# Rotary attention of a small decoder: scores made a second time with the keys on the partitions, the negated row maxima added by the tensor engine, and no probabilities turned

## The chip, the cores and the metric

One Trainium2 chip, one program on all 8 of its cores, each core with its own batch element. The metric is the device time in microseconds of the slowest core. Names of engines as in the profile: PE is the tensor engine's matmul, PEld its weight load, DVE the vector engine, ACT the scalar engine, POOL GpSimd, SP the engine that issues most transfers.

## The reference, cut to what matters

A two-layer decoder on x of shape (8, 128, 128) in float32: a Taylor attention, a differential cross attention, a mixture of experts, then the rotary attention that this change touches, a gated cross attention and six local attention and feed-forward layers. The rotary attention has 16 heads of 8 dimensions and no mask:

```python
def _L1_attn_ref(x, w_qkv, w_out, b_out):
    H = 16; hd = D // H; scale = hd ** (-0.5)
    qkv = jnp.einsum('bsd,ed->bse', x, w_qkv)
    qkv = qkv.reshape(B, S, 3, H, hd).transpose(2, 0, 3, 1, 4)
    q, k, v = (qkv[0], qkv[1], qkv[2])
    q = _apply_rope(q, cos, sin); k = _apply_rope(k, cos, sin)
    scores = jnp.einsum('bhqd,bhkd->bhqk', q, k) * scale
    attn = jax.nn.softmax(scores, axis=-1)
    out = jnp.einsum('bhqk,bhkd->bhqd', attn, v)
    out = out.transpose(0, 2, 1, 3).reshape(B, S, D)
    return jnp.einsum('bsd,ed->bse', out, w_out) + b_out

x = x + _L1_attn_ref(_layernorm(x, axis=-1), L1_attn_w_qkv, L1_attn_w_out, L1_attn_b_out)
```

## The kernel before, in words

Everything stays in SBUF, and each engine has its instructions in an order written out by hand; semaphores tie the engines together. A stage begins when the one before it has added its result to `x` (`x_ready`), so the stages follow one another: whatever a stage takes more or less, the stages behind it start later or earlier.

The rotary attention is class `Rope`, with the helper `SoftmaxHeads` (`at`). Its 16 heads are worked in NG = 4 groups of G = 4 heads. After the projections, the rotation (L1084 to L1090) and two transposes (L1017), the queries of all heads stand in `rope_qT` (128 dimensions of all heads on the partitions, 128 tokens). The keys are written once per head into `kz` (in the trace `taylor_own_queries`), with zeros in the rows of the other heads, so that one product with the whole `qT` gives the scores of one head. DVE writes the key groups 0 and 1, POOL the groups 2 and 3 (L1002).

Per group, before the change:

- PE makes the scores of four heads in one product of 512 columns, queries on the partitions (L252), in one of four PSUM banks.
- DVE takes the row maxima (`dve_max`, L257) and writes scores less maxima to SBUF (`dve_less_max`, L265).
- ACT takes the exponential (L272).
- PE turns the four 128 x 128 blocks (`pe_turn`, L280), ACT copies them from PSUM to SBUF (`act_store`, L288), and PE multiplies them with the values (`pe_values`, L294), 9 columns a head, the ninth being the row sum.

PE issues the four score products first, and then, group after group, the turn of group g and the values of group g-1. Behind the last values stand three products that keep PE busy (`keep_clock`, L158), the division by the row sums (L1101, L1103), a transpose (L1044), its copy (L1069), the output projection (L1048) and the addition to `x` (L1107). The gated cross attention follows; its addition to `x` is L1224.

A float32 matmul appears in the trace as two weight loads and two matmul records; a float32 transpose appears as one of each. So 16 products of `pe_values` are 32 records, and 16 transposes are 16.

Of the kernel before, what the change touches and what calls it, by code (L numbers as in the profile page):

```python
# [16 lines left out]
P = 128  # L17
B, S, D = 8, 128, 128
H = 16
G = 4  # L20
NG = H // G
BANK = 512
# [22 lines left out]
VWS = HD_S + 1  # L45
# [58 lines left out]
def heads(ap, n):  # L104
    return ap.rearrange("p (h e) -> p h e", h=n)
# [119 lines left out]
class SoftmaxHeads:  # L225

    SCORE_BANKS, TURN_BANKS = (4, 5, 0, 1), (2, 3)
    RING = len(SCORE_BANKS)

    def __init__(self, core, name):
        self.core, self.nc, self.scale = core, core.nc, float(HD_S) ** -0.5
        self.mx = [core.sb(f"{name}_row_max{i}", [P, G]) for i in range(self.RING)]
        self.dif = [core.sb(f"{name}_less_max{i}", [P, BANK]) for i in range(2)]
        sems = ("scores_ready", "max_done", "dif_done", "exp_done", "turned", "probT_done", "values_done")
        (self.scores_ready, self.max_done, self.dif_done, self.exp_done, self.turned, self.probT_done,  # L240
         self.values_done) = (core.sem(f"{name}_{n}") for n in sems)

    def scores(self, u):
        return self.core.bank[self.SCORE_BANKS[u % self.RING]]

    def turn(self, u):
        return self.core.bank[self.TURN_BANKS[u % 2]]

    def pe_scores(self, pe, u, queries, keys):
        if u >= self.RING:  # L250
            pe.wait_ge(self.dif_done, u - self.RING + 1)
        self.nc.tensor.matmul(self.scores(u)[:, :], queries, keys, start=True, stop=True).then_inc(  # L252
            self.scores_ready, 1)

    def dve_max(self, dve, u):
        dve.wait_ge(self.scores_ready, u + 1)
        self.nc.vector.tensor_reduce(self.mx[u % self.RING][:, :], heads(self.scores(u)[:, :], G), AX,  # L257
                                     ALU.max).then_inc(self.max_done, 1)

    def dve_less_max(self, dve, u):  # L260
        i = u % 2
        if u >= 2:
            dve.wait_ge(self.exp_done, u - 1)
        dve.wait_ge(self.max_done, u + 1)
        self.nc.vector.tensor_tensor(heads(self.dif[i][:, :], G), heads(self.scores(u)[:, :], G),  # L265
                                     along(self.mx[u % self.RING][:, :], S), ALU.subtract).then_inc(self.dif_done, 1)

    def act_exp(self, act, u):
        act.wait_ge(self.dif_done, u + 1)
        if u >= NG:  # L270
            act.wait_ge(self.turned, u - NG + 1)
        self.nc.scalar.activation(self.core.prob[u % NG][:, :], self.dif[u % 2][:, :], ACT.Exp,  # L272
                                  scale=self.scale).then_inc(self.exp_done, 1)

    def pe_turn(self, pe, u):
        pe.wait_ge(self.exp_done, u + 1)
        if u >= 2:
            pe.wait_ge(self.probT_done, u - 1)
        for j in range(G):
            last = self.nc.tensor.transpose(self.turn(u)[:, j * S:(j + 1) * S],  # L280
                                            self.core.prob[u % NG][:, j * S:(j + 1) * S], self.core.table("ident"))
        last.then_inc(self.turned, 1)

    def act_store(self, act, u):
        act.wait_ge(self.turned, u + 1)
        if u >= NG:
            act.wait_ge(self.values_done, u - NG + 1)
        self.nc.scalar.copy(self.core.probT[u % NG][:, :], self.turn(u)[:, :]).then_inc(self.probT_done, 1)  # L288

    def pe_values(self, pe, u, out, first_head):  # L290

        pe.wait_ge(self.probT_done, u + 1)
        for j in range(G):
            last = self.nc.tensor.matmul(out[:, j * VWS:(j + 1) * VWS], self.core.probT[u % NG][:, j * S:(j + 1) * S],  # L294
                                         self.core.vs[:, first_head + j, :], start=True, stop=True)
        last.then_inc(self.values_done, 1)

# [127 lines left out]
class Taylor:  # L425
# [6 lines left out]
    def __init__(self, core, ln, context, at):  # L432
        self.core, self.nc, self.ln, self.context = core, core.nc, ln, context
        self.CH = H * HD_A // P
        self.w = core.sb("w_taylor", [P, WT_N])
        self.kT = core.sb("taylor_kT", [P, self.CH, S])
        self.qz = core.sb("taylor_own_queries", [P, H, S])
        self.sq = at.dif
        self.rz = core.sb("taylor_rz", [P, 2, NG, G])

        self.w_in = {n: core.sem(f"taylor_w_in_{n}") for n in "kvo"}
        names = ("qk_proj", "v_proj", "k_stored", "qz_ready", "v_stored", "scores_ready", "squared", "masked",
                 "out_ready", "sums_ready", "y_ready", "y_turned", "yT_stored", "o_ready")
        (self.qk_proj, self.v_proj, self.k_stored, self.qz_ready, self.v_stored, self.scores_ready,
         self.squared, self.masked, self.out_ready, self.sums_ready, self.y_ready, self.y_turned,
         self.yT_stored, self.o_ready) = (core.sem(f"taylor_{n}") for n in names)
        self.scores = [core.bank[4], core.bank[5]]
        self.out = [core.bank[6], core.bank[7]]
        self.half = [core.bank[2], core.bank[3]]

        self.TURNS = [(0, 4, 1), (4, 2, 2), (6, 2, 3)]
        self.ybank = [core.bank[2], core.bank[3], core.bank[4]]
# [181 lines left out]
class Diff:  # L634
# [7 lines left out]
    def __init__(self, core, ln, context, at):  # L642
        self.core, self.nc, self.ln, self.context = core, core.nc, ln, context
        self.UNITS, self.SCALE = MAPS * NG, float(HD_S) ** -0.5
        self.qT = core.sb("diff_qT", [P, MAPS, S])
        self.z = core.sb("diff_row_sums", [P, MAPS, H])
        self.rz2, self.mixed = core.sb("diff_rz2", [P, H]), core.sb("diff_mix_weight", [P, H])
        self.rz1 = core.sb("diff_rz1", [P, H])

        self.prob, self.mix = [core.prob[0:2], core.prob[2:4]], at.dif  # L650
        shape = [P, H, HD_S]
        self.o, self.sqr, self.oN = (core.sb(f"diff_{n}", shape) for n in ("o", "squares", "o_norm"))
        self.red, self.std = core.sb("diff_head_sums", [P, H]), core.sb("diff_head_std", [P, 2, H])
        self.oT, self.eps = core.sb("diff_oT", [P, S]), core.sb("diff_eps", [P, 1])
        core.fills.append((self.eps[:, :], LN_EPS))
        names = ("q_proj", "q_stored", "scores_ready", "nb_ready", "exp_done", "mix_ready", "turned",
                 "probT_done", "values_done", "chain", "ve_ready", "std_ready", "oN_ready", "oT_ready", "oT_stored",
                 "y_ready")


        (self.q_proj, self.q_stored, self.scores_ready, self.nb_ready, self.exp_done,
         self.mix_ready, self.turned, self.probT_done, self.values_done, self.chain, self.ve_ready,
         self.std_ready, self.oN_ready, self.oT_ready, self.oT_stored, self.y_ready) = (
             core.sem(f"diff_{n}") for n in names)
        self.scores = [core.bank[i] for i in (4, 5, 0, 7)]
        self.ring = len(self.scores)
        self.mx, self.nb = ([core.sb(f"diff_{n}{i}", [P, G]) for i in range(self.ring)]
                            for n in ("row_max", "exp_bias"))
        self.turn = [core.bank[i] for i in at.TURN_BANKS]
        self.out = core.bank[6]  # L670

    def gpsimd(self, pool):
# [292 lines left out]
class Rope:  # L965
# [39 lines left out]
    def tensor(self, pe):  # L1005
# [17 lines left out]
        def scores(g):  # L1023
# [3 lines left out]
                pe.wait_ge(self.kz_late_ready, g - self.DVE_KEYS + 1)  # L1027
            at.pe_scores(pe, g, self.qT[:, :], self.kz[:, g * G:(g + 1) * G, :])

        def values(g):  # L1030
            if g == 0:
                pe.wait_ge(self.v_stored, 1)
            at.pe_values(pe, g, self.out[:, g * G * VWS:], g * G)

        for g in range(NG):
            scores(g)
        for g in range(NG):
            at.pe_turn(pe, g)
            if g >= 1:
                values(g - 1)  # L1040
        values(NG - 1)
        core.keep_clock(5, 3)
        pe.wait_ge(self.o_ready, 2)
        nc.tensor.transpose(core.bank[0][:, 2 * S:3 * S], self.on[:, :, :].rearrange("p h e -> p (h e)"),  # L1044
# [6 lines left out]
    def scalar(self, act):  # L1051
# [10 lines left out]
        nc.scalar.copy(self.kT[:, :], core.bank[7][:, 0:S]).then_inc(self.k_stored, 1)  # L1062
        for g in range(NG):
            at.act_exp(act, g)
            if g >= 1:
                at.act_store(act, g - 1)
        at.act_store(act, NG - 1)
        act.wait_ge(self.oT_ready, 1)
        nc.scalar.copy(self.oT[:, :], core.bank[0][:, 2 * S:3 * S]).then_inc(self.oT_stored, 1)  # L1069

    def vector(self, dve):
# [23 lines left out]
            self.own_keys(nc.vector, g, core.bank[7]).then_inc(self.kz_ready, 1)  # L1095
        for g in range(NG):
            at.dve_max(dve, g)
            at.dve_less_max(dve, g)
        dve.wait_ge(at.values_done, NG)
        o3 = heads(self.out[:, 0:H * VWS], H)  # L1100
        nc.vector.reciprocal(self.rz[:, :], o3[:, :, HD_S]).then_inc(self.o_ready, 1)  # L1101
# [997 lines left out]
```

## Time and profile before

| what | value |
|---|---|
| times of three runs, slowest core | 293.88, 294.06, 292.71 us; median 293.88 us |
| span of the profiled execution, slowest core (6) | 291.4 us; its page gives no time of its own beside the span |
| spans of the eight cores | 286.8 to 291.4 us |
| PE busy | 254.9 us (87%) |
| DVE busy | 193.0 us (66%) |
| ACT busy | 156.8 us (54%) |
| POOL busy | 101.9 us (35%) |
| the group loop on core 6, first score product to the division by the row sums | 73.66 to 83.49 us |

The span runs from the first to the last instruction of a core; the time of a run is measured around it, so it is a little longer. Shares of busy time are means over stages that have different limits. What a change in the rotary stage is worth has to be read in that stage.

### The profile page before, as it was taken

The numbers are of one execution on the slowest core, as the hardware profiler recorded it, in microseconds if no ns is written. First come the engines' busy times: TensorE is split into PE (matmuls) and PEld (weight loads), VectorE is DVE, ScalarE is ACT, GpSimd is POOL, SyncE is SP. The second block draws the span as 40 slices with busy tenths as digits, with TensorE's granted clock in tenths as the row PEclk, the third lists the DMA queues.
The fourth block names the chain that finished last, engine by engine and source line by source line (L and its number), as shares of the span: only waits on it lengthen the run. The fifth ranks groups of instructions, "written<-read, shape, count | busy, mean of one in ns | idle before, by whom it ended". The sixth has DMA issues, their size and how long they took to land.

```text
span 291.4 us, 4438 instructions; the slowest of 8 cores (286.8 to 291.4 us)
## 1 busy us (share of the span) xinstructions
PE 254.9 (87%) x1425; PEld 172.0 (59%) x1425; DVE 193.0 (66%) x520; ACT 156.8 (54%) x414; POOL 101.9 (35%) x143
## 2 busy tenths in 40 slices
PE   5996899898897788989889988988898988998895
PEld 2483365796464445765467636863586556664683
DVE  1556992224822489747985599649975798569863
ACT  2341893334422158634983488527863588248841
POOL 3047000000201079205940297008900593039500
PEclk9799997999977999999999999999999999999999
DMA  7999999103700000000000900072004500000000
GB/s 166 190 325 347 281 291 290 45 0 105 261 0 0 0 2 2 1 2 0 0 2 7 358 0 2 0 241 127 0 0 153 213 0 3 0 0 3 0 2 10
DMA packets 3623, 24.98 MB, mean 86 GB/s; under 512 B 656, under 2 KB 1296, under 8 KB 2192
## 3 DMA queue, kind: packets, MB, share of 16 engines
q1 hardware_dynamic: 3456, 24.44, 26.8%
q10 hardware_dynamic: 144, 0.26, 0.3%
q8 instruction: 12, 0.20, 0.3%
q14 instruction: 11, 0.09, 0.1%
HBM read 24.63 MB, written 0.07 MB: 85 GB/s over the span
## 4 chain that ended last, share of the span: by engine, by line
PE 41%; DVE 29%; issue 16%; POOL 6%; ACT 4%; DMA 1%; POOLq 0%; DVEq 0%
DVE diff_own_keys L1748 5%; PE banks L158 5%; PE banks L1474 4%; DVE diff_own_keys L1765 4%; PE banks L1574 3%; PE banks L1508 3%; PE banks L919 3%; DVE diff_own_keys L1756 3%; DVE diff_own_keys L1754 3%; PE banks L929 2%; DVE k_norm L1774 2%; DVE ssq L1732 2%; PE banks L1397 2%; PE banks L1492 2%; PE banks L1438 2%
## 5 line engine op out<-in xcount | busy, mean ns | idle before, releaser
L194 POOL TENSOR_TENSOR ln_rstd<-ln_var_eps,minus_half 128x1 f32<-128x1 f32 x12 | 6.6, 548 | 125.2 <-DVE ln_var_eps L190 125.2
L1651 ACT ACTIVATE prob<-banks,exp_bias,rn 128x128 f32<-128x128 f32 x96 | 36.1, 458 | 3.4 <-DVE exp_bias L1790 3.0
L158 PE MATMUL banks<-band_bf,ident_bf 128*128 128x512 bf16 x132 | 37.7, 414 | 0.0
L1438 PE MATMUL banks<-own_kT,qT 128*128 128x256 f32 x96 | 26.8, 395 | 3.1 <-ACT qT L1632 2.7
L1367 POOL TENSOR_TENSOR rn<-ssq_floor,minus_half 128x4 f32<-128x4 f32 x24 | 29.0, 1209 | 0.5
L1358 POOL TENSOR_TENSOR rn<-ssq_floor,minus_half 128x4 f32<-128x4 f32 x24 | 24.9, 1038 | 2.0
L1474 PE MATMUL banks<-v,probT 128*128 128x65 f32 x192 | 24.5, 271 | 0.8 <-ACT probT L1659 0.8
L1474 PEld LDWEIGHTS banks<-v,probT 128*128 128x128 f32 x192 | 23.8, 192 | 2.3 <-issue 1.9
L1438 PEld LDWEIGHTS banks<-own_kT,qT 128*128 128x128 f32 x96 | 16.3, 189 | 13.7 <-ACT qT L1632 8.2
L1341 POOL TENSOR_SCALAR ssq_floor<-ssq 128x8 f32<-128x8 f32 (+1 forms) x30 | 8.1, 270 | 37.2 <-DVE ssq L1737 34.8
L158 PEld LDWEIGHTS banks<-band_bf,ident_bf 128*128 128x128 bf16 x132 | 14.1, 109 | 11.4 <-issue 4.1
L1640 ACT COPY own_kT<-banks 64x256 f32<-64x256 f32 x48 | 17.7, 368 | 4.5 <-PE banks L1419 4.2
L1401 PE MATMUL banks<-w_local,xsT 128*128 128x512 f32 x40 | 19.1, 593 | 0.0
L1780 DVE TENSOR_REDUCE row_max<-banks 128x4 f32<-128x512 f32 (+1 forms) x30 | 17.3, 578 | 2.2 <-PE banks L1438 2.2
L1363 POOL TENSOR_TENSOR diff_own_keys<-diff_own_keys 128x256 f32<-128x256 f32 x24 | 18.7, 780 | 0.0
L153 ACT ACT_TABLE_LOAD x14 | 18.0, 1283 | 0.2
L1457 PE MATMUL banks<-tables,prob 128*128 128x128 f32 x96 | 15.0, 279 | 2.6 <-ACT prob L1651 2.6
L1748 DVE TENSOR_TENSOR diff_own_keys<-banks,rot 128x512 f32<-128x512 f32 x24 | 16.4, 682 | 0.1
L1774 DVE TENSOR_TENSOR k_norm<-diff_own_keys,rn 128x256 f32<-128x256 f32 x24 | 15.3, 639 | 0.6
L1419 PE MATMUL banks<-tables,k_norm 128*128 128x128 f32 x48 | 10.0, 290 | 4.8 <-DVE k_norm L1774 4.8
L1457 PEld LDWEIGHTS banks<-tables,prob 128*128 128x128 f32 x96 | 10.6, 144 | 5.7 <-DVE diff_own_keys L1756 4.8
L1410 PE MATMUL banks<-tables,diff_own_keys 128*128 128x128 f32 x48 | 9.9, 287 | 4.0 <-POOL diff_own_keys L1363 3.3
(253 smaller groups left out, 549.0 us busy)
## 6 DMA issues: line engine op xcount, KB each, us to landing
w_local<-in_w_local SPq DMA_DIRECT2D x4, 2585.5 KB, 22.3
moe_weights_in_out<-in_w_local SPq DMA_DIRECT2D x2, 2585.5 KB, 11.6
moe_weights_in_out<-in_moe_w SPq DMA_DIRECT2D x4, 1024.0 KB, 17.2
layer_vectors<-in_layer_vectors SPq DMA_DIRECT2D x1, 1152.0 KB, 23.8
w_taylor<-in_w_taylor SPq DMA_DIRECT2D x2, 512.0 KB, 8.1
w_cross<-in_w_cross SPq DMA_DIRECT2D x1, 514.0 KB, 24.2
w_diff<-in_w_diff SPq DMA_DIRECT2D x1, 384.0 KB, 7.1
vectors<-in_vectors SPq DMA_DIRECT2D x1, 324.5 KB, 10.8
```

The costliest lines, as they stand in the source:

```text
L153: self.nc.scalar.activation(self.table_scratch[:, n:n + 1], self.v[:, 0, VWF - 1:VWF], function)
L158: self.nc.tensor.matmul(self.bank[bank][:, :], self.identb[:, :], self.maskb[:, :], start=True, stop=True)
L1358: nc.gpsimd.tensor_tensor(self.rn[g][:, G:], self.ssc[i][:, G:], core.mhalf[:, 0:G], ALU.pow).then_inc(self.rn_ready, 1)
L1363: nc.gpsimd.tensor_tensor(self.sm[i][:, 0:G, :], self.t1[i][:, 0:G, :], self.t2[i][:, 0:G, :], ALU.add).then_inc(self.sm_ready, 1)
L1367: nc.gpsimd.tensor_tensor(self.rn[g][:, 0:G], self.ssc[i][:, 0:G], core.mhalf[:, 0:G], ALU.pow).then_inc(self.rn_ready, 1)
L1401: nc.tensor.matmul(bank[:, :], self.xsT[:, :], self.wl(l, "qkv")[:, k * BANK:(k + 1) * BANK], start=True, stop=True).then_inc(done, 1)
L1438: last = nc.tensor.matmul(self.scores[k][:, h * S:(h + 2) * S], self.qT[g % 2][:, c, :], self.kz[g % 2][:, c, :, :], start=False, stop=(h ...
L1457: last = nc.tensor.transpose(self.turned_p(k)[:, (h - first) * S:(h - first + 1) * S], core.prob[h // G][:, h % G * S:(h % G + 1) * S], ident)
L1474: last = nc.tensor.matmul(self.out[k][:, (h - first) * VWF:(h - first + 1) * VWF], core.probT[h // G][:, h % G * S:(h % G + 1) * S], core. ...
L1651: last = nc.scalar.activation(core.prob[g][:, h * S:(h + 1) * S], self.scores[k][:, j * S:(j + 1) * S], ACT.Exp, bias=self.nb[k % 2][:, j: ...
L1748: nc.vector.tensor_tensor(t1, ps, by_kind(rot[:, :, 0:HD_F]), ALU.mult)
L1774: nc.vector.tensor_tensor(self.kn[i][:, :, :], self.sm[i][:, G:, :], along(self.rn[g][:, G:], HD_F), ALU.mult).then_inc(self.kn_ready, 1)
```

## The change

The probabilities are no longer turned. PE makes the scores twice. The first product is as before (queries on the partitions), and DVE takes from it the row maxima, now with the sign turned in the same instruction. The second is made per head with the keys as the stationary operand and the queries as the moving one, so that keys stand on the partitions. Into the same PSUM columns PE then adds, for each head, a product whose stationary operand is the column of negated maxima spread over 128 columns (a broadcast view) and whose moving operand is the identity; that gives each query its negated maximum on every key's partition. ACT takes the exponential straight from PSUM and writes it where the values product reads it. The subtraction on DVE, the 16 transposes and the four copies on ACT are gone. The score banks shrink from four to two, and the second scores have three banks of their own. PE's order is written out anew. In the other stages only the name of a shared scratch buffer changes.

```diff
-    SCORE_BANKS, TURN_BANKS = (4, 5, 0, 1), (2, 3)
-    RING = len(SCORE_BANKS)
+    SCORE_BANKS, TURNED_BANKS = (4, 5), (3, 2, 1)
...
     def pe_scores(self, pe, u, queries, keys):
-        if u >= self.RING:
-            pe.wait_ge(self.dif_done, u - self.RING + 1)
+        if u >= 2:
+            pe.wait_ge(self.max_done, u - 1)
...
+    def pe_turned(self, pe, u, queries, keys):
+        if u >= 3:
+            pe.wait_ge(self.exp_done, u - 2)
+        for j in range(G):
+            self.nc.tensor.matmul(self.turned(u)[:, j * S:(j + 1) * S], keys[:, j, :], queries, start=(j == 0),
+                                  stop=False)
+        pe.wait_ge(self.max_done, u + 1)
+        for j in range(G):
+            last = self.nc.tensor.matmul(self.turned(u)[:, j * S:(j + 1) * S],
+                                         self.mx[u][:, j:j + 1].to_broadcast([P, S]), self.core.table("ident"),
+                                         start=False, stop=(j == G - 1))
+        last.then_inc(self.turned_ready, 1)
+
     def dve_max(self, dve, u):
         dve.wait_ge(self.scores_ready, u + 1)
-        self.nc.vector.tensor_reduce(self.mx[u % self.RING][:, :], heads(self.scores(u)[:, :], G), AX,
-                                     ALU.max).then_inc(self.max_done, 1)
-
-    def dve_less_max(self, dve, u):
...
+        self.nc.vector.tensor_reduce(self.mx[u][:, :], heads(self.scores(u)[:, :], G), AX, ALU.max,
+                                     negate=True).then_inc(self.max_done, 1)
 
     def act_exp(self, act, u):
-        act.wait_ge(self.dif_done, u + 1)
-        if u >= NG:
-            act.wait_ge(self.turned, u - NG + 1)
-        self.nc.scalar.activation(self.core.prob[u % NG][:, :], self.dif[u % 2][:, :], ACT.Exp,
+        act.wait_ge(self.turned_ready, u + 1)
+        self.nc.scalar.activation(self.core.probT[u][:, :], self.turned(u)[:, :], ACT.Exp,
                                   scale=self.scale).then_inc(self.exp_done, 1)
 
-    def pe_turn(self, pe, u):
...
-    def act_store(self, act, u):
...
+    def pe_values(self, pe, u, out, first_head):
+
         pe.wait_ge(self.exp_done, u + 1)
...
+        def turned(g):
+            if g == 1:
+                pe.wait_ge(self.v_stored, 1)
+            at.pe_turned(pe, g, self.qT[:, :], self.kz[:, g * G:(g + 1) * G, :])
...
-        for g in range(NG):
-            scores(g)
-        for g in range(NG):
-            at.pe_turn(pe, g)
-            if g >= 1:
-                values(g - 1)
-        values(NG - 1)
+        scores(0)
+        scores(1)
+        turned(0)
+        scores(2)
+        turned(1)
+        values(0)
+        scores(3)
+        turned(2)
+        values(1)
+        turned(3)
+        values(2)
+        values(3)
         core.keep_clock(5, 3)
...
         for g in range(NG):
             at.act_exp(act, g)
-            if g >= 1:
-                at.act_store(act, g - 1)
-        at.act_store(act, NG - 1)
...
         for g in range(NG):
             at.dve_max(dve, g)
-            at.dve_less_max(dve, g)
```

## Rows read from the trace of the kernel before

**Rows 1.** Span and mean granted TensorE clock of cores.
```profile
core 2: 290.4 us, clock 0.982
core 3: 290.5 us, clock 0.993
core 5: 289.6 us, clock 0.999
core 6: 291.4 us, clock 0.977
```

**Rows 2.** Chain that ended last, core 6: start, length, what.
```profile
74.48 2.04 POOL taylor_own_queries L1002 x2
76.52 10.48 issue
```

**Rows 3.** Timeline, core 6: start, length, engine, line, operation, [idle before, releaser].
```profile
73.66 4.04 PE L252 MATMUL banks<-taylor_own_queries,rope_qT 128*128 128x512 f32 x8 [0.88 <-DVE taylor_own_queries L1002]
...
74.79 0.69 DVE L257 TENSOR_REDUCE softmax_row_max<-banks 128x4 f32<-128x512 f32 x1 [0.69 <-PE banks L252]
75.52 0.69 DVE L265 TENSOR_TENSOR softmax_less_max<-banks,softmax_row_max 128x512 f32<-128x512 f32 x1
...
79.62 0.69 DVE L265 TENSOR_TENSOR softmax_less_max<-banks,softmax_row_max 128x512 f32<-128x512 f32 x1
...
79.79 0.63 PE L280 MATMUL banks<-tables,prob 128*128 128x128 f32 x4
...
80.26 0.96 PE L294 MATMUL banks<-v_small,probT 128*128 128x9 f32 x8
80.35 0.63 ACT L272 ACTIVATE prob<-softmax_less_max 128x512 f32<-128x512 f32 x1 [0.29 <-DVE softmax_less_max L265]
...
81.07 0.63 PE L280 MATMUL banks<-tables,prob 128*128 128x128 f32 x4
...
81.54 1.92 PE L294 MATMUL banks<-v_small,probT 128*128 128x9 f32 x16
81.74 0.59 ACT L288 COPY probT<-banks 128x512 f32<-128x512 f32 x1 [0.29 <-PE banks L280]
...
83.49 0.26 DVE L1101 RECIPROCAL rope_rz<-banks 128x16 f32<-128x16 f32 x1 [3.18 <-PE banks L294]
```

**Rows 4.** Timeline, core 6, expert stage: products of 128 columns with a weight load each.
```profile
62.40 1.06 PE L929 MATMUL banks<-moe_weights_in_out,moe_hT 128*128 128x128 f32 x8
...
63.30 1.06 PE L919 MATMUL banks<-xT,moe_weights_in_out 128*128 128x128 f32 x8
...
64.19 0.50 PE L929 MATMUL banks<-moe_weights_in_out,moe_hT 128*128 128x128 f32 x3
```

**Rows 5.** One line at a time: ns min/median/max, first and last start.
```profile
L929 PE MATMUL banks<-moe_weights_in_out,moe_hT x25: 275/275/275, 60.6 to 66.0; 128*128 128x128 f32 x25
L252 PE MATMUL banks<-taylor_own_queries,rope_qT x8: 592/592/697, 73.7 to 77.1; 128*128 128x512 f32 x8
L561 ACT ACTIVATE softmax_less_max<-banks x4: 597/597/597, 10.7 to 16.7; 128x512 f32<-128x512 f32 x4
```

**Rows 6.** Timeline, core 2: the last values at half clock.
```profile
79.92 3.49 PE L294 MATMUL banks<-v_small,probT 128*128 128x9 f32 x16
```

**Rows 7.** Busy time in stretches: length, PE (x) PEld (x) DVE (x) ACT (x) POOL (x), clock; core 6, then 5.
```profile
81.00:84.00 3.00, 3.00 (x25) 2.48 (x25) 0.47 (x2) 1.04 (x2) 0.00 (x0) 0.93 0.00 0
84.00:87.00 3.00, 3.00 (x10) 1.34 (x9) 0.99 (x5) 0.27 (x1) 0.00 (x0) 0.50 0.00 0
...
84.00:87.00 3.00, 2.16 (x10) 0.87 (x9) 0.97 (x6) 0.27 (x1) 0.63 (x2) 1.00 0.00 0
```

**Rows 8.** Division's and cross addition's starts, core 5 (first two), then core 6.
```profile
L1101 DVE RECIPROCAL rope_rz<-banks x1: 259/259/259, 83.4 to 83.4; 128x16 f32<-128x16 f32 x1
L1224 DVE SCALAR_TENSOR_TENSOR x<-cross_gated,x x1: 293/293/293, 96.6 to 96.6; 128x128 f32<-128x128 f32 x1
...
L1224 DVE SCALAR_TENSOR_TENSOR x<-cross_gated,x x1: 292/292/292, 98.4 to 98.4; 128x128 f32<-128x128 f32 x1
```

More of the change, by code:

```diff
@@ L225 @@
 class SoftmaxHeads:
-    SCORE_BANKS, TURN_BANKS = (4, 5, 0, 1), (2, 3)
-    RING = len(SCORE_BANKS)
+    SCORE_BANKS, TURNED_BANKS = (4, 5), (3, 2, 1)
     def __init__(self, core, name):
         self.core, self.nc, self.scale = core, core.nc, float(HD_S) ** -0.5
[L237 to L241, printed above, removed]
+        self.mx = [core.sb(f"{name}_minus_max{i}", [P, G]) for i in range(NG)]
+        self.scratch = [core.sb(f"{name}_scratch{i}", [P, BANK]) for i in range(2)]
+        sems = ("scores_ready", "max_done", "turned_ready", "exp_done", "values_done")
+        self.scores_ready, self.max_done, self.turned_ready, self.exp_done, self.values_done = (
+            core.sem(f"{name}_{n}") for n in sems)
@@ L243, in scores, with turned @@
     def scores(self, u):
-        return self.core.bank[self.SCORE_BANKS[u % self.RING]]
-    def turn(self, u):
-        return self.core.bank[self.TURN_BANKS[u % 2]]
+        return self.core.bank[self.SCORE_BANKS[u % 2]]
+    def turned(self, u):
+        return self.core.bank[self.TURNED_BANKS[u % 3]]
     def pe_scores(self, pe, u, queries, keys):
-        if u >= self.RING:
-            pe.wait_ge(self.dif_done, u - self.RING + 1)
+        if u >= 2:
+            pe.wait_ge(self.max_done, u - 1)
@@ L255, in dve_max @@
     def dve_max(self, dve, u):
         dve.wait_ge(self.scores_ready, u + 1)
-        self.nc.vector.tensor_reduce(self.mx[u % self.RING][:, :], heads(self.scores(u)[:, :], G), AX,
-                                     ALU.max).then_inc(self.max_done, 1)
-    def dve_less_max(self, dve, u):
[L261 to L266, printed above, removed]
+        self.nc.vector.tensor_reduce(self.mx[u][:, :], heads(self.scores(u)[:, :], G), AX, ALU.max,
+                                     negate=True).then_inc(self.max_done, 1)
@@ L276, in pe_turn @@
         pe.wait_ge(self.exp_done, u + 1)
-        if u >= 2:
-            pe.wait_ge(self.probT_done, u - 1)
         for j in range(G):
-            last = self.nc.tensor.transpose(self.turn(u)[:, j * S:(j + 1) * S],
-                                            self.core.prob[u % NG][:, j * S:(j + 1) * S], self.core.table("ident"))
-        last.then_inc(self.turned, 1)
-    def act_store(self, act, u):
[L285 to L294, printed above, removed]
+            last = self.nc.tensor.matmul(out[:, j * VWS:(j + 1) * VWS], self.core.probT[u][:, j * S:(j + 1) * S],
                                          self.core.vs[:, first_head + j, :], start=True, stop=True)
@@ L437, in __init__ @@
         self.qz = core.sb("taylor_own_queries", [P, H, S])
-        self.sq = at.dif
+        self.sq = at.scratch
         self.rz = core.sb("taylor_rz", [P, 2, NG, G])
@@ L648, in __init__ @@
         self.rz1 = core.sb("diff_rz1", [P, H])
-        self.prob, self.mix = [core.prob[0:2], core.prob[2:4]], at.dif
+        self.prob, self.mix = [core.prob[0:2], core.prob[2:4]], at.scratch
         shape = [P, H, HD_S]
@@ L668, in __init__ @@
                             for n in ("row_max", "exp_bias"))
-        self.turn = [core.bank[i] for i in at.TURN_BANKS]
+        self.turn = [core.bank[i] for i in (2, 3)]
         self.out = core.bank[6]
@@ L1028, in scores @@
             at.pe_scores(pe, g, self.qT[:, :], self.kz[:, g * G:(g + 1) * G, :])
+        def turned(g):
+            if g == 1:
+                pe.wait_ge(self.v_stored, 1)
+            at.pe_turned(pe, g, self.qT[:, :], self.kz[:, g * G:(g + 1) * G, :])
         def values(g):
-            if g == 0:
-                pe.wait_ge(self.v_stored, 1)
             at.pe_values(pe, g, self.out[:, g * G * VWS:], g * G)
-        for g in range(NG):
-            scores(g)
-        for g in range(NG):
-            at.pe_turn(pe, g)
-            if g >= 1:
-                values(g - 1)
-        values(NG - 1)
+        scores(0)
[10 more added lines that the diff above has]
+        values(3)
         core.keep_clock(5, 3)
```

## The prediction, made before the changed kernel was run

> **What bounds the kernel now.** I looked at the cores first [rows 1]. The four rows shown lie within 1.9 us of each other, and the slowest, core 6, has the lowest clock of them (0.977), core 5 nearly the full one (0.999); where the difference lies comes below. Then the chain: it follows the rotary stage up to the key writes on POOL, which end at 76.52, and after that shows 10.48 us as "issue" [rows 2]. So it names no cause for the group loop, and I read the loop from the timeline [rows 3].
>
> The reader is to see three things there. First, DVE is the slow engine of the loop: from the first maximum at 74.79 to the end of the last subtraction at 79.62 + 0.69 = 80.31 it needs 5.52 us for four pairs, 1.38 us a pair, with no gap. Second, behind the last subtraction hangs a serial tail: exponential to 80.98, four transposes from 81.07, copy 81.74 to 82.33, and the values, which end so that the division starts at 83.49. Third, the tail is not empty on PE: 16 value records run from 81.54 on without a gap, which is 8 of group 2 and 8 of group 3. PE is nearly as full as DVE. That is the point on which this change turns, and the page's 87% of PE doesn't say it; a sum over the loop does.
>
> **Unit costs on PE.** The duration of one record is not what it costs in a stream. Eight records of 128 columns with a weight load each start at 62.40, the next eight at 63.30, the next at 64.19 [rows 4]: 0.895 us for eight, 0.112 each, though one lasts 275 ns [rows 5]. The difference, 0.163 us, is what the last one needs to come out. A 512-column score record lasts 592 ns [rows 5]; less 163 it takes 0.43 us of the stream, so a score product (two records) 0.86 us. Four transposes start at 81.07 and the next values at 81.54 [rows 3]: 0.47 us. Eight value records take about the same as eight of 128 columns, though they have 9: sixteen from 81.54 at 0.112 end at 83.33, and 0.16 to come out gives 83.49, which is exactly when the division starts. So at 128 columns and below a record costs 0.112 us whatever its width.
>
> **PE before:** four scores 3.44, sixteen transposes 1.88, four groups of values 4 x 0.895 = 3.58; together 8.90 us in a loop of 83.49 - 73.66 = 9.83 us. It has 0.9 us of slack in all.
>
> **What is removed.** Four subtractions of 0.69 us on DVE, four copies of 0.58 on ACT, and the transposes, 1.88 us on PE. With DVE down to four maxima (2.76 us) and ACT to four exponentials (2.5 us), both fall far from the path.
>
> **What is added.** Per head, one more score product and one product for the maxima, each float32, so each two records: 4 groups x 8 products x 2 = 64 records. At 0.112 that is 7.16 us on PE, 1.79 us a group. Added less removed: 5.28 us more on an engine that had 0.9 us of slack. The exponential now reads PSUM; the nearest row is a PSUM read of ACT of the same shape, 597 ns [rows 5] against 630 from SBUF, so at nothing more. The sign turned inside the maximum is put at nothing: one instruction of the same shape, and it would have to grow by over 0.7 us to be seen behind PE.
>
> **The new order, step by step, core 6.** I walk PE's order and see whether any wait is still open when PE arrives. Score 0 from 73.66, score 1 to 75.38. Second scores of group 0 to 76.27; maximum 0 is over at 75.5, so its addition runs at once, to 77.17. Score 2 needs keys that POOL has finished by 76.52 for both its groups [rows 2] and the score bank read by maximum 0: to 78.03. Group 1 of the turned scores to 79.82, values 0 (exponential 0 runs from 77.35 to 77.97) to 80.72, score 3 to 81.58, turned 2 to 83.37 (maximum 2 was done near 78.9), values 1 to 84.27, turned 3 to 86.06, values 2 to 86.95, and exponential 3, from about 86.25 to 86.85, is just in time for values 3, which end at 87.84. No wait is open anywhere, the narrowest by 0.1 us. So the loop is PE's sum alone: 3.44 + 7.16 + 3.58 = 14.18 us from 73.66, plus 0.16 to come out: the division starts at 88.00 where it started at 83.49. **The term is +4.5 us.** The copy, the turn and the exponential that stood in the old tail are now hidden, but behind work that is longer than they were. What follows the division is the same code. The transfer queue has no wait on this stage, so nothing starts earlier or later there than the stages themselves.
>
> **Two prices that the trace does not show.** No operand in this trace is a broadcast stationary one. From below: 0.112 a record, as every contiguous load of 128 columns here. From above: the slowest stream of such records is the one at half clock, sixteen in 3.49 us or 0.218 each [rows 6]; 32 maxima records at that price would add 32 x 0.106 = 3.4 us. I take 0.112, since width did not matter for the rows above and the number of weight columns is the same. The Trainium skill (TensorE: Matmul & The Clock Gate, section LDWEIGHTS) puts a weight load at columns over 1.2 GHz, 107 ns for 128, whatever the rows hold; by it the sum would be 64 x 0.107 = 6.85 instead of 7.16 us. The second price is the switch between phases at each wait. In the old order the phases joined without a visible gap (79.79, 80.26, 81.07, 81.54 are 4, 8 and 4 records apart at their rates), so nothing from below; 0.1 us at each of 12 joints, 1.2 us, from above.
>
> **The clock.** On core 6 the granted clock falls to 0.50 between 84 and 87, right behind the values and transposes, while core 5 with the same instructions keeps 1.00 [rows 7]. From the division to the cross addition core 6 takes 98.4 - 83.5 = 14.9 us, core 5 13.2 [rows 8]. So up to 1.7 us of the slowest core's time is a fall of the clock that could vanish when the loop consists of products of full width. It could also stay, since the last two groups of values are still 9 columns wide. I take a third of it, -0.6 us, between 0 and -1.7.
>
> **Sum.** 4.5 - 0.6 = +3.9 us. The profiled span was 291.4 us and would become 295.3. The runs' median of 293.88 lies 2.5 us above that span; I carry the difference unchanged: 297.8 us. Less than 0.5% (1.5 us) is what a measurement of this kernel can't tell from no change, so this is clearly slower.
>
> **Rivals.**
> - *Clock given back in full.* The half-speed stretches near this stage vanish on the slow cores; then +4.5 - 1.7 = +2.8, 296.7 us, or down to 295.8 if later ones vanish as well. For it: three of the four cores shown have a mean clock below 0.995 now [rows 1]. Against: core 5 shows that it isn't certain even with the old instructions. The Trainium skill (TensorE: Matmul & The Clock Gate, Part 4: PE-mode transpose) says that transposes don't count as busy for the clock in the way products do. By that rule, removing sixteen and adding products would keep the clock, and this rival would be the outcome; the falls seen here do come behind transposes. Chance 0.17.
> - *Half clock inside the loop.* Core 2 had it before: sixteen value records in 3.49 us instead of 1.92 [rows 6], +1.57. Now the whole loop is PE-bound, so a fall there is paid in full: 298.4 + 1.6 = 300.0 us. Against: the loop is denser than before. Chance 0.06.
> - *Dearer broadcast loads or joints.* +1.2 to +3.4 on top: 299.0 to 301.2 us. Chance 0.09.
> - *Not slower.* PE does not become the bound, because the 64 added records stream faster than the rows say. To end at 83.49 PE's sum must be 9.67 us, which leaves 9.67 - 7.02 = 2.65 us for 64 records, 0.041 each; with the clock's 1.7 us given back in full 0.068 each. Above these prices it is slower. At 0.041 the time is 293.9 us, and each hundredth less would be 0.64 us faster. For it: only that DVE was the bound and is relieved. Against: 25 records of that shape at 0.112. Chance 0.04.
> - The forecast itself has what is left, 0.64.
>
> **Range.** From the clock given back (295.8) to the half clock in the loop (300.0); the two ends leave out the not-slower case and the dear half of the broadcast loads. Chances: slower 0.94; within 0.5% 0.03; faster 0.03, the last two being the not-slower rival and what I can't see.
>
> **What would show it.** Right: in the loop PE without a gap for about 14.2 us, 64 new records 0.11 us apart, DVE idle between maxima, ACT's exponentials waiting for PE, the division some 14.3 us after the first score product instead of 9.8, at full clock. The clock term is right if the stretch from the division to the cross addition shortens on the slow cores. Wrong: if new records are well below 0.11 us apart, if the additions of maxima stand apart from the others in price, if PE waits for `max_done` or the exponential, or if the loop lengthens as said and later stages give it back.

## The result, and the profile after

The changed kernel takes 297.77 us, the median of 4 runs (296.44 to 298.39); the kernel before, with one run more, 293.42 us (292.71 to 294.06). The ratio is 1.0131, 95% interval [1.0089, 1.0173]: slower, by 1.3%. The forecast was 297.8 us, in a range of 295.8 to 300.0. In some executions of the kernel before and of most experiments the cores of a die take some 9 us longer at a mean clock near 0.89; the ratios given here leave these out, and experiments 1 to 4, of which hardly any other execution is left (so the ratio of 1.0508 on record for experiment 2 is not used), are read from the loop.

The profiled execution took 298.39 us with a span of 296.6 us on its slowest core. The cores first, as in [rows 1]: span and mean granted clock.

```profile
core 0: 294.0 us, clock 0.994
core 1: 295.3 us, clock 0.982
...
core 3: 294.5 us, clock 1.000
...
core 6: 292.1 us, clock 0.994
core 7: 296.6 us, clock 0.988
```

The mean over the eight spans is 289.4 us before and 294.3 after, +4.9 us. Now the group loop on core 7, the timeline that answers [rows 3]. L248 is the first score product, L255 the second scores, L259 the added maxima, L278 the values, L266 the maxima, L271 the exponential.

```profile
74.72 1.96 PE L248 MATMUL banks<-taylor_own_queries,rope_qT 128*128 128x512 f32 x4 [0.87 <-DVE taylor_own_queries L986]
...
76.51 1.05 PE L255 MATMUL banks<-rope_qT,taylor_own_queries 128*128 128x128 f32 x8
...
77.40 1.06 PE L259 MATMUL banks<-tables,softmax_minus_max 128*128 128x128 f32 x8
...
78.30 1.02 PE L248 MATMUL banks<-taylor_own_queries,rope_qT 128*128 128x512 f32 x2
78.50 0.60 ACT L271 ACTIVATE probT<-banks 128x512 f32<-128x512 f32 x1 [3.02 <-PE banks L259]
...
82.89 0.69 DVE L266 TENSOR_REDUCE softmax_minus_max<-banks 128x4 f32<-128x512 f32 x1 [2.85 <-PE banks L248]
...
86.27 1.06 PE L259 MATMUL banks<-tables,softmax_minus_max 128*128 128x128 f32 x8
...
87.16 1.91 PE L278 MATMUL banks<-v_small,probT 128*128 128x9 f32 x16
87.36 0.60 ACT L271 ACTIVATE probT<-banks 128x512 f32<-128x512 f32 x1 [2.08 <-PE banks L259]
...
89.11 0.26 DVE L1089 RECIPROCAL rope_rz<-banks 128x16 f32<-128x16 f32 x1 [5.52 <-PE banks L278]
```

The first score product starts at 74.72 and the division at 89.11: 14.39 us, where [rows 3] have 9.83. The second scores start at 76.51, the additions 0.89 later, the next score product 0.90 after that. Eight records take the same time with a broadcast stationary operand as with any other. DVE and ACT now do the waiting: 2.85 us ahead of one maximum, about 2 to 3 us ahead of the exponentials shown, and behind the first score product no PE row up to the division has an idle time in brackets. DVE is idle for 5.52 us ahead of the division, until PE's values are there; before it was 3.18 us.

One measure is easy to take in every run below, on every core: from the start of the copy of the queries (ACT, `rope_qT`) to the start of the division. It is the loop and the 0.84 us ahead of it. In the kernel before it is 10.7 us on seven cores and 12.3 on core 2, which is at half clock in its last values [rows 6]; in the changed kernel it is 15.2 or 15.3 us on all eight. The stretch from the division to the cross addition [rows 8] has a mean of 14.0 us before and 14.0 after.

### The profile page after: what moved, and what is told of

Same layout as the page of the kernel before. It is cut to its first block, busy times and chain, and to the rows that moved or that the text cites. A ratio compares the mean times of both kernels' runs of the same rounds, so it can differ in the third digit from the quotient of the medians.

```text
span 296.6 us, 4523 instructions; the slowest of 8 cores (292.1 to 296.6 us)
## 1 busy us (share of the span) xinstructions
PE 259.3 (87%) x1473; PEld 178.0 (60%) x1473; DVE 190.7 (64%) x516; ACT 154.8 (52%) x410; POOL 101.9 (34%) x143
## 4 chain that ended last, share of the span: by engine, by line
PE 41%; DVE 29%; issue 17%; POOL 6%; ACT 4%; DMA 1%; POOLq 0%; DVEq 0%
DVE diff_own_keys L1736 5%; PE banks L158 4%; PE banks L1462 4%; DVE diff_own_keys L1753 4%; PE banks L1562 3%; PE banks L1496 3%; DVE k_norm L1762 3%; PE banks L903 2%; DVE diff_own_keys L1744 2%; DVE diff_own_keys L1742 2%; PE banks L913 2%; DVE ssq L1720 2%; PE banks L1385 2%; PE banks L1480 2%; PE banks L1426 2%
## 5 line engine op out<-in xcount | busy, mean ns | idle before, releaser
L158 PE MATMUL banks<-band_bf,ident_bf 128*128 128x512 bf16 x132 | 36.3, 402 | 0.0
L1426 PEld LDWEIGHTS banks<-own_kT,qT 128*128 128x128 f32 x96 | 16.3, 189 | 13.8 <-ACT qT L1620 8.3
L158 PEld LDWEIGHTS banks<-band_bf,ident_bf 128*128 128x128 bf16 x132 | 13.9, 107 | 10.7 <-issue 3.1
L1762 DVE TENSOR_TENSOR k_norm<-diff_own_keys,rn 128x256 f32<-128x256 f32 x24 | 15.3, 639 | 0.6
```

What stands on the lines that cost most here:

```text
L158: self.nc.tensor.matmul(self.bank[bank][:, :], self.identb[:, :], self.maskb[:, :], start=True, stop=True)
L1426: last = nc.tensor.matmul(self.scores[k][:, h * S:(h + 2) * S], self.qT[g % 2][:, c, :], self.kz[g % 2][:, c, :, :], start=False, stop=(h ...
L1762: nc.vector.tensor_tensor(self.kn[i][:, :, :], self.sm[i][:, G:, :], along(self.rn[g][:, G:], HD_F), ALU.mult).then_inc(self.kn_ready, 1)
```

## The experiments

From the copy of the queries to the division all eight cores of a run agree to 0.1 us in the first three experiments.

**1. The maxima not added.** The 16 products that add them go; first scores and maxima stay, and PE's wait for the maxima moves to the values. The exponential is thus taken without the shift.

```diff
         for j in range(G):
-            self.nc.tensor.matmul(self.turned(u)[:, j * S:(j + 1) * S], keys[:, j, :], queries, start=(j == 0),
-                                  stop=False)
-        pe.wait_ge(self.max_done, u + 1)
-        for j in range(G):
-            last = self.nc.tensor.matmul(self.turned(u)[:, j * S:(j + 1) * S],
-                                         self.mx[u][:, j:j + 1].to_broadcast([P, S]), self.core.table("ident"),
-                                         start=False, stop=(j == G - 1))
+            last = self.nc.tensor.matmul(self.turned(u)[:, j * S:(j + 1) * S], keys[:, j, :], queries, start=(j == 0),
+                                         stop=(j == G - 1))
         last.then_inc(self.turned_ready, 1)
...
     def pe_values(self, pe, u, out, first_head):
 
+        pe.wait_ge(self.max_done, u + 1)
         pe.wait_ge(self.exp_done, u + 1)
```

> The changed kernel without the 16 products that add the maxima (32 records); the first scores and the maxima are still made, and the exponential is taken without the shift. Theory (the loop is the tensor engine's sum, every record 0.112 us): the loop shortens from 14.4 to 10.8 us, the time by 3.6 us against the changed kernel, 0.9 us above the kernel before. Rival A (broadcast stationary operands are dearer than others): it shortens by more than 4.5 us. Rival B (the loop is held by waits on the maxima or the exponentials, the products hide in them): it shortens by less than 2 us.

Measured on core 0, one line at a time (duration, then first and last start):

```profile
L1047 ACT COPY rope_qT<-banks x1: 266/266/266, 69.3 to 69.3; 128x128 f32<-128x128 f32 x1
...
L1085 DVE RECIPROCAL rope_rz<-banks x1: 257/257/257, 81.0 to 81.0; 128x16 f32<-128x16 f32 x1
```

11.7 us, 3.5 less than in the changed kernel, or a loop of 10.9 us. 3.5 us over 32 records is 0.11 each. So the broadcast operand is not dearer than another, and the products hide in no wait. The gain reaches the end of the program: from the copy of the queries to the end, cores 0 and 1, at a clock of 0.994, take 219.5 and 219.4 us, where the cores of the changed kernel whose clock also falls behind the stage take 222.7 to 222.9.

**2. The second scores twice.**

```diff
-        for j in range(G):
-            self.nc.tensor.matmul(self.turned(u)[:, j * S:(j + 1) * S], keys[:, j, :], queries, start=(j == 0),
-                                  stop=False)
+        for r in range(2):
+            for j in range(G):
+                self.nc.tensor.matmul(self.turned(u)[:, j * S:(j + 1) * S], keys[:, j, :], queries, start=(j == 0),
+                                      stop=(r == 0 and j == G - 1))
```

> The changed kernel with the second scores made twice in each group (32 records more, same result). Theory: the loop lengthens by 32 x 0.112 = 3.6 us, to 18.0 us, and the time with it. Rival B (waits hold the loop): under 2 us.

Core 2:

```profile
L1052 ACT COPY rope_qT<-banks x1: 266/266/266, 72.8 to 72.8; 128x128 f32<-128x128 f32 x1
...
L1090 DVE RECIPROCAL rope_rz<-banks x1: 259/259/259, 91.6 to 91.6; 128x16 f32<-128x16 f32 x1
```

18.8 us, 3.6 more than in the changed kernel, on all eight cores. The four cores at a clock of 0.994 and above have spans of 296.2 to 299.2 us, a mean of 298.1, against 294.3: what the loop became longer by reached the end. Together with the first experiment, 32 records more or less move the loop by their own price both ways, which no loop held by waits would do.

**3. The kernel before with the second scores as a burden.** Subtraction, turn and copies stay.

```diff
+        def unused(g):
+            for j in range(G):
+                nc.tensor.matmul(core.bank[7][:, j * S:(j + 1) * S], self.kz[:, g * G + j, :], self.qT[:, :],
+                                 start=(j == 0), stop=(j == G - 1))
+
+        pe.wait_ge(self.k_stored, 1)
         for g in range(NG):
+            unused(g)
             at.pe_turn(pe, g)
```

> The kernel before with the second scores as extra products whose result nobody reads, one group of 8 records ahead of each turn; subtraction, turn and copies stay. Theory (before, the tensor engine had 0.9 us of slack in a loop of 9.83): its sum becomes 8.90 + 3.58 = 12.48, the loop 12.6 us, the time +2.8 us. Rival (VectorE was the bound and the tensor engine had room): under +1 us.

Core 0:

```profile
L1066 ACT COPY rope_qT<-banks x1: 265/265/265, 71.3 to 71.3; 128x128 f32<-128x128 f32 x1
...
L1108 DVE RECIPROCAL rope_rz<-banks x1: 257/257/257, 85.1 to 85.1; 128x16 f32<-128x16 f32 x1
```

13.8 us, +3.1 where +2.8 was expected and under +1 by the rival. So of 3.6 us of products 0.5 found room in the kernel before, and not 0.9. The timeline of this run shows PE waiting for POOL's keys ahead of the third and fourth score products:

```profile
72.15 4.04 PE L252 MATMUL banks<-taylor_own_queries,rope_qT 128*128 128x512 f32 x8 [0.88 <-DVE taylor_own_queries L1002]
...
74.07 0.30 PEld L252 LDWEIGHTS banks<-taylor_own_queries,rope_qT 128*128 128x128 f32 x2 [0.79 <-POOL taylor_own_queries L1002]
...
75.07 0.30 PEld L252 LDWEIGHTS banks<-taylor_own_queries,rope_qT 128*128 128x128 f32 x2 [0.70 <-POOL taylor_own_queries L1002]
...
76.03 1.05 PE L1039 MATMUL banks<-rope_qT,taylor_own_queries 128*128 128x128 f32 x8
```

These brackets are idle time of the weight loader, part of which lies under running products. What is left shows in the first and the last line: from the first score product to the first extra one it is 3.88 us, where four score products need 3.44. These 0.44 us are idle time of PE in a place that products further back in its order cannot use. The new order puts the second scores of group 0 ahead of score 2, and there PE waits for no keys.

**4. The maxima in bfloat16.** The shift of a query is the same for all its keys, so its rounding drops out.

```diff
-        self.mx = [core.sb(f"{name}_minus_max{i}", [P, G]) for i in range(NG)]
+        self.mx = [core.sb(f"{name}_minus_max{i}", [P, G], BF16) for i in range(NG)]
...
-                                         self.mx[u][:, j:j + 1].to_broadcast([P, S]), self.core.table("ident"),
+                                         self.mx[u][:, j:j + 1].to_broadcast([P, S]), self.core.identb[:, :],
```

> The changed kernel with the negated maxima rounded to bfloat16 and the bfloat16 identity, so that each added product is one record instead of two (the shift is the same for all keys of a query, so it drops out of the softmax). Theory, a record costs 0.11 us by its weight load, whatever the type: 16 records fewer, -1.8 us, loop 12.6 us. If a bfloat16 record with 128 columns is cheaper than a float32 one: down to half, -2.7 us, loop 11.7 us. Rival B (waits): no change.

Core 1, the timeline around the first additions (L259):

```profile
72.88 0.32 PEld L259 LDWEIGHTS banks<-ident_bf,softmax_minus_max 128*128 128x128 bf16 x4
72.99 0.39 PE L259 MATMUL banks<-ident_bf,softmax_minus_max 128*128 128x128 bf16 x4
73.16 0.30 PEld L248 LDWEIGHTS banks<-taylor_own_queries,rope_qT 128*128 128x128 f32 x2
```

Four weight loads from 72.88 to the next one at 73.16: 0.07 us a record, not 0.112. From copy to division 12.7 us on four cores, -2.5, near the expectation for the cheaper record: 16 records fewer at 0.112 and 16 cheaper by 0.042 make 2.46. On the other four it is 13.0 or 13.1, because the clock falls inside the last values again. It still takes 2.0 us more than the loop before. The profiled execution took 296.08 us, with a mean of the eight spans of 292.0 us, 2.3 below the changed kernel's. From the division to the cross addition the mean is 14.7 us instead of 14.0: falls of the clock took back part of the gain.

**5. No shift at all.** Neither first scores nor maxima, and no addition of them, as in the first experiment; the waits for the keys move into `turned`. 64 records are left of 104. This drops the guard against large scores, which on these inputs isn't needed.

```diff
-        scores(0)
-        scores(1)
         turned(0)
-        scores(2)
         turned(1)
         values(0)
-        scores(3)
         turned(2)
...
-        for g in range(NG):
-            at.dve_max(dve, g)
```

> Keys on the partitions, but no shift at all: neither the first scores, nor the maxima, nor their addition; the exponential of the bare scores (on these inputs they stay small enough). Theory: only 32 second-score records and 32 value records are left, 7.16 us; from the copy of the queries to the division 8.2 us, against 10.7 before and 15.2 in the changed kernel; the time 2.0 to 2.5 us below the kernel before. Rival (with so little work on the tensor engine, the late keys on POOL or the exponentials hold the loop): 9.2 us or more, the time within 1.5 us of the kernel before.

Measured 290.2 us, ratio to the kernel before 0.9876 [0.983, 0.9923]: faster than it, and than the changed kernel. That is 3.6 us below the kernel before, between 2.3 and 5.0, where 2.0 to 2.5 were expected; the mean of the eight spans, 287.2 us against 289.4, is 2.2 below. Core 1, one line at a time:

```profile
L1046 ACT COPY rope_qT<-banks x1: 266/266/266, 73.9 to 73.9; 128x128 f32<-128x128 f32 x1
...
L1082 DVE RECIPROCAL rope_rz<-banks x1: 257/257/257, 82.2 to 82.2; 128x16 f32<-128x16 f32 x1
```

8.3 us on seven cores, 8.5 on one; 8.2 were expected. Turning the scores around is therefore no loss in itself. What costs is to keep the first scores beside them for the sake of the maxima. How much of the 2.4 us less than before comes from the turning and how much from leaving out the maxima is not shown: no run takes the maxima out of the kernel before.

**6. More filler products behind the changed kernel's stage.** This asks about the clock, where the prediction had -0.6 us. In the changed kernel it falls on seven of eight cores, and never in the loop. Core 7, busy time in stretches, the granted clock being the third number from the end:

```profile
88.00:92.00 4.00, 3.84 (x22) 1.98 (x21) 1.47 (x6) 0.27 (x1) 0.00 (x0) 1.00 0.01 4
92.00:94.50 2.50, 0.72 (x4) 0.53 (x5) 0.73 (x1) 0.27 (x1) 1.23 (x2) 1.00 0.00 0
95.00:98.00 3.00, 2.64 (x9) 1.56 (x9) 0.89 (x3) 0.89 (x4) 0.00 (x0) 0.50 0.00 0
```

PE is busy 0.72 of 2.5 us there, waiting for the normalised x, and the half clock comes behind it.

```diff
-LN_DUM, TURN_DUM = [0, 4, 6, 3, 5], [0, 2, 0, 0, 0]
+LN_DUM, TURN_DUM = [0, 4, 6, 3, 10], [0, 2, 0, 0, 0]
```

> The changed kernel with 10 instead of 5 filler products ahead of the cross attention's normalised x. In the changed kernel the clock falls on seven of eight cores, always after the tensor engine's idle stretch there, and costs 0.9 us (12.2 us instead of 11.3 from addition to addition). If the idle stretch is what drops the clock, 11.3 us on nearly all cores, the time 0.5 to 0.9 us lower. If something else does (the many small products in the loop), no change.

Core 0 of this run:

```profile
80.00:92.00 12.00, 11.85 (x85) 9.06 (x83) 2.45 (x8) 2.06 (x4) 0.88 (x2) 1.00 0.01 1
92.00:94.50 2.50, 1.44 (x9) 0.94 (x8) 0.73 (x2) 0.89 (x3) 0.36 (x1) 1.00 0.00 0
95.00:98.00 3.00, 2.70 (x16) 1.37 (x13) 0.59 (x2) 1.00 (x3) 0.00 (x0) 1.00 0.00 0
```

All eight cores keep 1.00 from 76 to 100 us, and from addition to addition they take 11.3 or 11.4 us; in the changed kernel seven take 12.2 to 12.4 and one 11.3. The mean of the eight spans is 293.2 us instead of 294.3. The ratio to the kernel before is 1.0115 [1.0059, 1.017] beside 1.0131: the 0.9 us are seen in the traces, but the time can't tell them.

**7. No shift, and more filler products.** The edits of experiments 5 and 6 together.

> No shift at all and 10 filler products: both together, if they add, 2.5 to 3.3 us below the kernel before; if the filler products collide with the normalised x, which now comes as early as before, no better than without them.

0.9865 [0.9798, 0.9933] beside 0.9876 without the fillers: the gains don't show as a sum in the time, which rests on two executions here. In the trace the fillers do their work (11.3 or 11.4 us from addition to addition on all cores, and a mean of the spans of 286.1 us instead of 287.2), but on two cores the clock falls earlier, and the tail from the division to the addition to `x` takes 2.5 or 2.6 us instead of 1.8.

**8. VectorE's instruction stream refilled.** The changed kernel loses another 0.4 us far behind its stage. From the cross addition to the end all eight cores take 193.0 us before (one 193.1) and 193.4 after. The place is the last layer: in the kernel before, core 5 runs its three gated products as one row, while core 3 of the changed kernel has a gap ahead of the third. First the kernel before, then the changed one, both from the timeline:

```profile
285.67 0.95 DVE L1915 SCALAR_TENSOR_TENSOR moe_hT<-banks,moe_weights_in_out,moe_hT 128x128 f32<-128x128 f32 x3 [0.60 <-ACT moe_hT L1704]
```

```profile
290.29 0.70 DVE L1903 SCALAR_TENSOR_TENSOR moe_hT<-banks,moe_weights_in_out,moe_hT 128x128 f32<-128x128 f32 x2 [0.60 <-ACT moe_hT L1692]
...
291.23 0.35 DVE L1903 SCALAR_TENSOR_TENSOR moe_hT<-banks,moe_weights_in_out,moe_hT 85x128 f32<-85x128 f32 x1 [0.24 <-issue]
```

The gap itself is 0.24 us, and the row with it lasts 1.29 us instead of 0.95; all eight cores show the same. The experiment puts four one-column writes, with waits, where the subtractions stood:

```diff
+        self.filler, self.fill_done = core.sb("rope_filler", [P, NG]), core.sem("rope_fill_done")
...
         for g in range(NG):
             at.dve_max(dve, g)
+            if g >= 2:
+                dve.wait_ge(at.max_done, g)
+            dve.wait_ge(at.max_done, g + 1)
+            nc.vector.tensor_scalar(self.filler[:, g:g + 1], core.x[:, 0:1], 1.0, None, ALU.add).then_inc(self.fill_done, 1)
```

> The changed kernel with four one-column writes on VectorE, and the old waits, in the places where the subtractions stood. From the cross addition to the end the kernel before took 193.0 us on every core, the changed one 193.4, all of it a gap on VectorE in the last layer for which the profile names no releaser. Theory (the gap depends on where in VectorE's instruction stream that place lies, which the missing instructions moved): 193.0 to 193.1 us. Rival (it comes from the shift in time or from the other engines): 193.4 us again. The loop keeps its 15.2 us from the copy of the queries to the division.

193.0 to 193.2 us on the eight cores, and the gap is gone; core 5:

```profile
292.51 0.96 DVE L1908 SCALAR_TENSOR_TENSOR moe_hT<-banks,moe_weights_in_out,moe_hT 128x128 f32<-128x128 f32 x3 [0.59 <-ACT moe_hT L1697]
```

The loop stays at 15.2 to 15.3 us. So the gap follows VectorE's stream of instructions, not the shift in time. The other runs bear this out, though their stages end earlier or later by up to 3.6 us: experiments 1, 2, 4 and 6, with the changed kernel's VectorE stream, have the gap (0.24 or 0.26 us); experiments 3 and 9, with the stream of before, have none, and neither have 5 and 7, in which eight instructions are missing and not four. What in the engine makes it at that place is not shown.

**9. More filler products in the kernel before.** The edit is that of the sixth experiment.

> The kernel before with 10 instead of 5 filler products ahead of the cross attention's normalised x. In it the clock falls earlier than in the changed kernel, in the tail of the loop, on most cores. If the fall belongs to the sparse loop, the fillers come too late for those cores: from the division to the cross addition 13.1 us on some cores, 13.6 to 14.5 on others, the time 0 to 0.6 us lower. If the idle stretch alone makes it, 13.1 us on all eight, as in the changed kernel with the fillers.

Ratio 1.0019 [0.9987, 1.0051]: no difference. Seven of the eight cores fall in the tail of the loop, ahead of the fillers. Core 1:

```profile
80.00:84.00 4.00, 3.84 (x21) 2.15 (x21) 1.32 (x5) 0.28 (x2) 0.00 (x0) 0.84 0.00 0
84.00:86.00 2.00, 2.00 (x6) 0.71 (x5) 0.89 (x2) 0.00 (x0) 1.24 (x2) 0.50 0.00 0
```

From the division to the cross addition it is 13.1 us on one core and 13.8 to 14.3 on the others. The same fillers kept the clock on all eight cores of the changed kernel.

## Why the prediction was right

**The bound.** The prediction said that the loop would be PE's sum alone, 14.18 us and 0.16 to come out, 14.34 in all. It measured 14.39. No wait holds PE in the loop, as the walk through the order had it, and experiments 1 and 2 moved the loop by 3.5 us down and 3.6 up for 32 records.

**The unit price.** 0.112 us a record, read from the spacing of streams in the expert stage and not from the 275 ns of one record, held for the second scores and the additions: eight in 0.89 to 0.90 us, which is nearer to it than to the 0.107 that the prediction set beside it. The broadcast operand costs the same; of the two bounds the lower was the right one, which excludes the rival of dearer loads. The rival of a not slower kernel asked for 0.041 a record and is excluded by the same rows.

**The slack before.** The prediction put it at 0.9 us; experiment 3 makes it 0.5 for products placed behind the four score products. The other 0.4 lie where PE waits for POOL's keys. The forecast was not hurt, since the changed order doesn't have that wait and the forecast was PE's whole sum, into which the slack doesn't enter.

**The clock: the term that was mis-sized.** The prediction took 0.6 us off, a third of core 6's 1.7. Before, the clock fell in the loop or its tail on five of the eight cores. From the division to the addition to `x` these take 2.0 to 2.7 us, the others 1.9. After, it is 1.8 or 1.9 on all eight, but the clock falls behind the idle stretch ahead of the cross attention on seven: the mean from division to cross addition is 14.0 us before and after, so over the cores the term is zero. The time is that of the slowest core, though, and for this one something was gained: core 7 after takes 14.1 us, core 6 before 14.9. More executions say the same: over 26 of the kernel before, taken beside the experiments, the slowest span lies on average 2.5 us above the mean of the eight, and over the four of the changed kernel 1.8 us. That these 0.7 us come from falls that are now alike on seven cores is likely, but no run shows it. Experiment 6 shows that 0.9 us were there to be had, with fillers that the change did not bring. The Trainium skill (TensorE: Matmul & The Clock Gate, Part 4: PE-mode transpose) says that transposes don't count as busy the way products do. This case doesn't separate that rule from others: experiment 3 keeps all sixteen transposes, adds real products between them, and has no fall in loop or tail on any core; experiments 4 and 5 have no transposes in the loop and do have falls in it or right behind it.

**What was missing.** The 0.4 us gap in the last layer stood in no step. In the eight cores' mean the terms are +4.35 us in the loop (4.55 without core 2, whose fall inside the loop is in the mean before), 0.0 behind it, +0.4 at the end, and +0.15 by which the stage happened to start later: together the +4.9 of the spans. Against this mean both errors of the forecast have the same sign, the clock's -0.6 that didn't come and the gap's +0.4 that wasn't foreseen, and make up the 1 us that 4.9 is above the forecast 3.9. The medians of the times, which follow the slowest core, moved by less than the mean of the spans, by 4.35 us; the 0.7 us above point the same way.

**How much was luck.** The loop's term is a hit of the mechanism. That the median of 297.77 us falls on the 297.8 us of the forecast is not: the change was 0.45 us larger than forecast, and the forecast started from a median of 293.88 us that one more run brought down by 0.46 us, to 293.42. The two cancel.

## What to carry to other kernels

Before an edit moves work from one engine to another, add up in that stage what the receiving engine already issues at its streaming price, the distance between starts, and compare it with the stage's length: here 8.9 of 9.8 us on an engine that was not the bound left no room for 64 records. A quantity that drops out of the result, as the shift of a softmax does, can be rounded or, where the inputs allow it, left out: here rounding took back 2.5 of the 4.5 us, and leaving it out gave the only version faster than the kernel before. Fillers kept the clock where they stood ahead of the fall (experiment 6) and did nothing for one that had begun before them (experiment 9), and an edit can move the place of the fall.

## What the runs showed of the hardware

- A record with 9 moving columns and one with 128 cost the same 0.112 us in a stream of float32 products with a weight load each; a bfloat16 record of 128 columns with its load costs 0.07 us, from the spacing of four loads and from the 2.5 us that the loop lost in experiment 4.
- A stationary operand that is one column spread over 128 by a broadcast view costs no more than a full one (0.89 to 0.90 us for eight records, both).
- Four instructions fewer on VectorE in one stage opened a gap of 0.24 us on that engine, some 200 us later in the program, on every core, and four fillers in their places closed it; with eight instructions fewer there was none.
